# Score banks seeded by ScalarE's copy, four expert chunks weighed ahead of the second norm, and the output product behind the next group's first scores

## The chip, the cores and the metric

One core of one Trainium2 chip runs the whole computation. The metric is the device time of one execution in microseconds (us); the times given are those of several executions of the same program, and one further execution was taken with the hardware profiler.

## What is computed

One layer of cross attention and one layer of experts over 16 sequences of 128 tokens with 128 features, in float32:

```python
# attention: 16 heads of 8 features, ALiBi-like bias per head
scores = einsum(Q, K) / sqrt(8) + m[h] * softplus(1000 + |i - j|)
x = x + softmax(scores) @ V @ Wo.T + bo          # Q from layernorm(x), K and V from ctx
# experts: 16 with 64 hidden features, the best 2 per token, and one shared with 128
xf = layernorm(x)
probs = softmax(xf @ Wr); cw = probs of the best two, else 0
routed = sum_e cw[:, e] * ((silu(xf @ Wg[e]) * (xf @ Wu[e])) @ Wd[e])
x = x + routed + (silu(xf @ Sg) * (xf @ Su)) @ Sd
```

## The kernel before

The 16 sequences are taken in NG = 8 groups of NB = 2 sequences (T = 256 tokens). The five engines run programs of their own, written out by hand, that meet at semaphores: the order of the lines in each `step` is the order in which that engine works, and a wait holds up everything that is behind it on its engine. `step(f, a, p, q, abuf)` does four things at once: the experts of group f, the attention of group a = f + 1, the query and key projections of group p = f + 2, and the first norm of group q = f + 3. `run_steps` calls it for f = 0, in a hardware loop for f = 1 to 4, and for f = 5 and 6, where first q and then p fall away. `first` comes before it, and the experts of group 7 are a tail of their own.

Attention. `scores(a, b, g, buf)` computes for sequence b of the group the scores of four heads (group g of NHG = 4) into the PSUM bank `ps_s[g % 2]`; VectorE's `row_max` takes the row maxima. The maxima are split in two float16 parts (`max_high`, a cast, and `max_low`), transposed (`shift_T`), and put back as extra rows of the operands. `scores_T` then computes the scores a second time, transposed and shifted, ScalarE takes their exponential, and `weigh_values`, `values_T`, `attention_T` and `project_out` finish. For the maximum only heads 0 to 3 (g = 0) get their bias. Before the change `scores` starts that bank with one matmul of a distance table and a table of slopes:

```python
if g == 0:
    mm(bank[:], dist16[:], slope_hi[:, 0:HG, :], start=True, stop=False, skip_group_check=True)
```

The second pass has the same bias made once (`bias_T`) and copied into its banks, by ScalarE (`seed_first`) and VectorE (`seed`).

Second norm. `residual1` adds the output product to x, VectorE takes mean and variance (`norm2_stats`, `norm2_mean`), GpSimd's `inverse_deviation2(a, b)` makes the inverse deviation `rstd2` and the offset `nmr2` for one sequence, ScalarE's `norm2` writes x2n, TensorE transposes it (`expert_in_T`), ScalarE and VectorE split it into `x2_hi` and `x2_lo`.

Experts. The hidden features are NCH = 9 chunks of 128: chunks 0 to 7 are the 16 experts, chunk 8 is the shared one. `up(f, c)` computes gate and up products of a chunk in one of two PSUM banks (six matmuls), ScalarE's `tanh`, VectorE's `gate` and `hidden` make the hidden values; `up(f, c)` waits for `hidden` of chunk c - 2. The router's softmax and top two are `router`, `router_max`, `router_shift`, `router_exp` and `route(f, 0..6)`, which end in the weights `cw`. They are transposed, copied (`weights_copy`), written to DRAM and read back replicated over the partitions as `crep` by four DMAs (`spread_weights`, on SyncE's queue; two DMAs for chunks 0 to 3, two for 4 to 7). GpSimd's `weigh_experts(f, pair, buf)` multiplies two chunks by `crep`; it waits for the half of `crep` that holds them. `down(f, chunks, ...)` multiplies the weighed chunks by wd, mostly one step later (`late_down`), and `residual2` adds the result. In the tail VectorE weighs two of group 6's chunks itself (`weigh_late`).

## Time and profile before

| | us |
|---|---|
| median of 3 runs (lowest, highest) | 233.81 (232.51, 236.1) |
| profiled execution | 234.2 |
| its span, first to last instruction | 232.4 |

| engine | busy, us | share of the span |
|---|---|---|
| TensorE matmul (PE) | 214.3 | 92% |
| TensorE weight load (PEld) | 176.3 | 76% |
| VectorE (DVE) | 176.2 | 76% |
| ScalarE (ACT) | 118.9 | 51% |
| GpSimd (POOL) | 74.1 | 32% |

The mean granted clock of TensorE is 0.992 of full speed. Seven steps follow one another, of 24 to 25 us each. Times in a timeline are counted from the start of the span. A row of the timeline may stand for several instructions (x8), and a row's duration runs from the first start to the last end, with matmuls overlapping the next. In brackets stands how long the engine sat idle ahead of the row, and what ended it. A tile's name in the trace can be that of another that lies in the same place: `x_all` is also x1_all, `x_hi` and `x_lo` are x2_hi and x2_lo, `ve` and `nmr` are ve2 and nmr2 in the rows shown, `stats` are those of norm1 where two stand together.

### The profile page before, as it was taken

To read this page: it belongs to the slowest core of one execution; us is meant where nothing else is said; L and a number is where in the kernel's file an instruction comes from. 1 tells how busy PE (TensorE), PEld (TensorE's weight loads), DVE (VectorE), ACT (ScalarE), POOL (GpSimd) and SP (SyncE) were. 2 spreads that over 40 slices of the span, in tenths; PEclk is the share of its full clock that TensorE was granted. 3 is DMA by queue.
4 is the path that set the end of the run, shared out by engine and by line. 5 is a ranking of instruction groups with operands and counts; after the bars stand their busy time and mean duration, and the time that the engine had idled before them with its cause. 6 is when DMAs were issued, how large, how long until landed. Compare 5 with 4: busy or idle time off the path is not lost.

```text
span 232.4 us, 6077 instructions
## 1 busy us (share of the span) xinstructions
PE 214.3 (92%) x1938; PEld 176.3 (76%) x1938; DVE 176.2 (76%) x612; ACT 118.9 (51%) x283; POOL 74.1 (32%) x178
## 2 busy tenths in 40 slices
PE   2979876979999999999999999999999999989995
PEld 2767454866888878977897779878897789868884
DVE  4589646895799769986799579967985797664891
ACT  8467546276344754374436643663457335763310
POOL 2520025000680139111941086106800590046000
PEclk9999999799999999999999999999999999999999
DMA  4564288134303280327032621434124600350000
GB/s 158 155 112 151 80 125 295 59 93 119 68 19 88 59 200 3 104 52 188 16 103 49 150 53 56 89 95 116 37 72 97 158 0 4 95 116 0 1 25 23
DMA packets 13079, 20.24 MB, mean 87 GB/s; under 512 B 2800, under 2 KB 9440, under 8 KB 12544
## 3 DMA queue, kind: packets, MB, share of 16 engines
q1 hardware_dynamic: 12624, 18.77, 32.2%
q10 hardware_dynamic: 432, 1.19, 1.5%
q8 instruction: 12, 0.20, 0.4%
q14 instruction: 11, 0.09, 0.1%
HBM read 16.03 MB, written 3.78 MB: 85 GB/s over the span
## 4 chain that ended last, share of the span: by engine, by line
PE 53%; issue 14%; DVE 13%; DMA 9%; POOL 4%; ACT 3%; SPq 2%; DVEq 0%; ACTq 0%; POOLq 0%
PE ps_up L526 10%; PE ps_m L554 8%; PE ps_pv L459 5%; PE ps_up L531 4%; PE ps_st L440 4%; DVE nmax L978 4%; DMA stacks_sb<-qk_dram 4%; PE ps_s L382 3%; PE ps_pv L466 3%; POOL hid L1325 2%; DVE tg L1082 2%; PE ps_m L481 2%; DMA wd_sb<-in_wd 2%; PE ps_up L323 2%; DMA qk_dram<-qk_parts 2%
## 5 line engine op out<-in xcount | busy, mean ns | idle before, releaser
L978 DVE TENSOR_REDUCE nmax<-ps_s 128x4 f32<-128x512 f32 x64 | 42.7, 683 | 2.7 <-PE ps_s L382 2.1
L750 ACT ACTIVATE probs<-ps_st 128x512 f32<-128x512 f32 x64 | 36.8, 591 | 11.1 <-PE ps_st L440 10.7
L802 ACT ACTIVATE th<-ps_up 128x256 f32<-128x256 f32 x72 | 27.7, 384 | 26.9 <-PE ps_up L531 26.3
L554 PE MATMUL ps_m<-wd_sb,hid 128*128 128x128 f32 x288 | 40.3, 278 | 0.2 <-DVE hid L1224 0.2
L1082 DVE SCALAR_TENSOR_TENSOR tg<-th,ps_up 128x256 f32<-128x256 f32 x72 | 29.8, 414 | 13.2 <-ACT th L802 12.7
L1325 POOL TENSOR_TENSOR hid<-hid,crep 128x256 f32<-128x256 f32 x54 | 37.7, 728 | 0.2 <-issue 0.2
L554 PEld LDWEIGHTS ps_m<-wd_sb,hid 128*128 128x128 f32 x288 | 36.2, 191 | 1.1 <-DVE hid L1224 0.4
L1088 DVE TENSOR_TENSOR hid<-tg,ps_up 128x256 f32<-128x256 f32 x72 | 29.7, 413 | 1.0
L526 PE MATMUL ps_up<-x_hi,wg_hi 128*128 128x256 f32 x72 | 26.3, 365 | 1.4 <-ACT x_hi L783 1.0
L1289 POOL TENSOR_TENSOR ve<-mv,eps_sb 128x1 f32<-128x1 f32 x16 | 3.0, 189 | 70.5 <-DVE mv L1029 70.5
L440 PE MATMUL ps_st<-stacks_sb 98*128 98x128 f16 x256 | 24.9, 220 | 0.7 <-DMA stacks_sb<-nmT 0.5
L1281 POOL TENSOR_TENSOR ve<-mv,eps_sb 128x2 f32<-128x2 f32 x8 | 1.5, 194 | 65.7 <-DVE mv L939 65.7
L440 PEld LDWEIGHTS ps_st<-stacks_sb 98*128 98x128 f16 x256 | 17.4, 97 | 5.9 <-issue 1.8
L382 PE MATMUL ps_s<-stacks_sb 96*128 96x128 f16 x256 | 20.9, 222 | 0.2 <-DVE nmax L978 0.2
L531 PE MATMUL ps_up<-x_lo,wg_hi 128*128 128x256 f32 x72 | 20.6, 286 | 0.0
L526 PE MATMUL ps_up<-x_hi,wu_lo 128*128 128x256 f32 x72 | 20.5, 285 | 0.0
L531 PE MATMUL ps_up<-x_lo,wu_hi 128*128 128x256 f32 x72 | 20.4, 284 | 0.0
L526 PE MATMUL ps_up<-x_hi,wu_hi 128*128 128x256 f32 x72 | 20.4, 283 | 0.0
L526 PE MATMUL ps_up<-x_hi,wg_lo 128*128 128x256 f32 x72 | 20.3, 282 | 0.0
L382 PEld LDWEIGHTS ps_s<-stacks_sb 96*128 96x128 f16 x256 | 17.4, 99 | 3.6 <-DVE nmax L978 0.9
L459 PE MATMUL ps_pv<-probs,v_aug 128*32 128x384 f32 (+1 forms) x256 | 17.1, 385 | 0.5 <-ACT probs L750 0.5
L526 PEld LDWEIGHTS ps_up<-x_hi,wg_hi 128*128 128x128 f32 x72 | 13.8, 192 | 4.5 <-issue 1.6
(148 smaller groups left out, 436.4 us busy)
## 6 DMA issues: line engine op xcount, KB each, us to landing
crep<-cw_dram SPq DMA_DIRECT2D x28, 256.0 KB, 4.6
stacks_sb<-qk_dram SPq DMA_DIRECT2D x32, 128.0 KB, 3.3
qk_dram<-qk_parts SPq DMA_DIRECT2D x16, 128.0 KB, 1.8
out_y<-x_all SPq DMA_DIRECT2D x8, 128.0 KB, 4.5
wg_sb<-in_wgT ACTq DMA_DIRECT2D x1, 576.0 KB, 3.4
wu_sb<-in_wuT ACTq DMA_DIRECT2D x1, 576.0 KB, 5.0
wd_sb<-in_wd SPq DMA_DIRECT2D x1, 576.0 KB, 4.3
x_all<-in_x SPq DMA_DIRECT2D x2, 256.0 KB, 4.2
```

The costliest lines, as they stand in the source:

```text
L382: last = mm(bank[:, o:o + P], qs[buf][0:ZROWS, h, b * P:(b + 1) * P], ks[buf][0:ZROWS, h, b * P:(b + 1) * P], start=(g > 0), stop=True, sk ...
L440: last = mm(bank[:, o:o + P], ks[buf][:, h, b * P:(b + 1) * P], qs[buf][:, h, b * P:(b + 1) * P], start=first, stop=True, skip_group_check ...
L459: last = mm(ps_pv[32 * c:32 * c + 32, r * 3 * P:(r * 3 + n) * P], v_aug[:, b, r, c, :], probs[:, b, h * P:(h + n) * P], start=True, stop=T ...
L526: mm(ps_up[c % 2][:, k, :], w[:, c, :], x2_hi[:], start=(k == 0 and n == 0), stop=False, skip_group_check=True)
L531: last = mm(ps_up[c % 2][:, k, :], hi[:, c, :], x2_lo[:], start=False, stop=True, skip_group_check=True)
L554: last = mm(ps_dn[:, b * P:(b + 1) * P], hid[:, buf, c, b * P:(b + 1) * P], wd_sb[:, c, :], start=(c == 0 and b == 0), stop=(c == SHARED), ...
L750: fn(probs[:, b, g * HG * P:(g + 1) * HG * P], scores_bank(a, g)[:], ACT.Exp).then_inc(exp_sb, 1)
L802: fn(th[:, c % 2, :], ps_up[c % 2][:, 0, :], ACT.Tanh, scale=0.5).then_inc(tanh_sb, 1)
L978: v.tensor_reduce(nmax[:, b, HG * g:HG * g + HG], ps_s[g % 2][:].rearrange("p (h j) -> p h j", h=HG), AX_X, ALU.max, negate=True).then_inc ...
L1082: v.scalar_tensor_tensor(out=tg[:, c % 2, :], in0=th[:, c % 2, :], scalar=1.0, in1=ps_up[c % 2][:, 0, :], op0=ALU.add, op1=ALU.mult).then_ ...
L1088: v.tensor_tensor(hid[:, buf, c, :], tg[:, c % 2, :], ps_up[c % 2][:, 1, :], ALU.mult).then_inc(hid_sb, 1)
L1325: g.tensor_tensor(hid[:, buf, c, :], hid[:, buf, c, :], crep[:, c, :], ALU.mult).then_inc(hc_sb, 1)
```

## The change

It consists of four parts. ScalarE's new `seed_scores` copies `bias_T` into `ps_s[0]`, once for each sequence, in place of the slope matmul, and signals `seeds_sb`; `scores` then waits for that, and adds on top (`start` is set only for the first head of a group g > 0). TensorE's `project_out(a, 1)` goes from the end of a step to behind `scores(a, 0, 0)` of the next, and the down chunks move: 0 to 3 ahead of the third score group, 4 and 5 behind the transpose of x2n, 6 and 7 one by one later. GpSimd weighs chunks 0 and 1 ahead of the first `inverse_deviation2` and chunks 2 and 3 between the two. ScalarE's and VectorE's orders follow: `norm2(f, 0)` at the head of the step, the query and key copies between the two `norm2`, `qk_low(p, 1)` ahead of `x2_low`, `row_max(a, 1, 2)` behind `hidden(f, 2)`, `norm1_stats` and `norm1` later. In the tail VectorE weighs chunks 4 and 5 in place of 2 and 3.

```diff
                         pe.wait_ge(act_pads, 3)
                 elif b == 0 and g == 1:
                     pe.wait_ge(v_sb, a + 1)
-                else:
+                elif g > 0 or at_start(a):
                     pe.wait_ge(max_sb, n - 1)
-                if g == 0:
+                if g == 0 and not at_start(a):
+                    pe.wait_ge(seeds_sb, 2 * a - 1 + b)
+                elif g == 0:
                     mm(bank[:], dist16[:], slope_hi[:, 0:HG, :], start=True, stop=False, skip_group_check=True)
                 for h in range(HG * g, HG * g + HG):
                     o = (h - HG * g) * P
                     last = mm(bank[:, o:o + P], qs[buf][0:ZROWS, h, b * P:(b + 1) * P],
                               ks[buf][0:ZROWS, h, b * P:(b + 1) * P],
-                              start=(g > 0), stop=True, skip_group_check=True)
+                              start=(g > 0 and h == HG * g), stop=True, skip_group_check=True)
                 last.then_inc(s_mm, 1)
...
-                    elif by_dve and 2 <= c < 2 + by_dve:
-                        pe.wait_ge(hv_sb, c - 1)
+                    elif by_dve and 4 <= c < 4 + by_dve:
+                        pe.wait_ge(hv_sb, c - 3)
                     else:
-                        pe.wait_ge(hc_sb, SHARED * f + c + 1 - by_dve)
+                        pe.wait_ge(hc_sb, SHARED * f + c + 1 - (by_dve if c > 4 else 0))
...
                 scores(a, 0, 0, abuf)
+                project_out(f, 1)
                 scores(a, 0, 1, abuf)
                 if p is not None:
                     project_q(p)
                     project_k(p)
-                late_down(0)
-                late_down(1)
+                late_down(0, 1, 2, 3)
                 scores(a, 0, 2, abuf)
                 scores(a, 0, 3, abuf)
                 expert_in_T(f)
-                late_down(2)
+                late_down(4, 5)
                 up(f, 0)
                 up(f, 1)
                 scores(a, 1, 0, abuf)
...
                 shift_T(a, 0)
                 router(f)
                 up(f, 2)
-                late_down(3)
-                late_down(4)
                 scores(a, 1, 2, abuf)
                 scores(a, 1, 3, abuf)
                 up(f, 3)
-                late_down(5)
+                late_down(6)
                 scores_T(a, 0, 0, abuf)
                 scores_T(a, 0, 1, abuf, f=f)
-                late_down(6)
                 late_down(7)
                 shift_T(a, 1)
                 second_half(f, a, p, q, abuf)
...
-                project_out(a, 1)
...
+            project_out(f, 1)
             keep_clock(6, ps_st[1][:, 0:P])
-            down(f - 1, (0, 1), 1 - last, f)
-            down(f - 1, (2, 3), 1 - last, by_dve=2)
+            down(f - 1, range(4), 1 - last, f)
+            down(f - 1, (4, 5), 1 - last, by_dve=2)
             expert_in_T(f)
             keep_clock(5, ps_st[1][:, 0:P])
             up(f, 0)
             router(f)
             up(f, 1)
             up(f, 2)
-            down(f - 1, (4,), 1 - last, by_dve=2)
             up(f, 3)
-            down(f - 1, (5,), 1 - last, by_dve=2)
+            down(f - 1, (6,), 1 - last, by_dve=2)
             up(f, 4)
-            down(f - 1, (6,), 1 - last, by_dve=2)
             weights_T_twice(f)
             up(f, 5)
...
+            def seed_scores(a, b):
+                act.wait_ge(max_sb, 2 * NHG * a + (NHG - 1 if b else -1))
+                if isinstance(a, int) and a == 1 and b == 0:
+                    act.wait_ge(bias_sb, 2)
+                fn(ps_s[0][:], bias_T[:, 0, :], ACT.Copy).then_inc(seeds_sb, 1)
...
                 attention_copy(0, 0)
                 values_copy(0, 1)
+                seed_scores(1, 0)
                 attention_copy(0, 1)
                 x_T(2)
-                norm2(0, 0)
                 act.wait_ge(s_wd, 16)
                 fn(wd_sb[:], wd_sb[:], ACT.Copy, scale=0.5).then_inc(wd_half, 1)
 
             def step(f, a, p, q, abuf):
+                norm2(f, 0)
+                if p is not None: qk_high(p, 1)
+                if p is not None: qk_high(p, 0)
                 norm2(f, 1)
-                if p is not None: qk_high(p, 1)
                 x2_high(f)
-                if p is not None: qk_high(p, 0)
+                seed_scores(a, 1)
...
                 values_copy(a, 1)
+                if p is not None: seed_scores(p, 0)
                 attention_copy(a, 1)
                 if q is not None: x_T(q)
                 tanh(f, 8)
-                norm2(a, 0)
...
                 row_max(a, 0, 2)
+                if p is not None: qk_low(p, 1)
                 x2_low(f)
                 row_max(a, 0, 3)
                 max_high(a, 0)
+                if p is not None: qk_low(p, 0)
+                max_low(a, 0)
                 gate(f, 0)
-                max_low(a, 0)
                 hidden(f, 0, 1 - abuf)
-                if p is not None: qk_low(p, 1)
                 row_max(a, 1, 0)
-                if p is not None: qk_low(p, 0)
                 gate(f, 1)
                 row_max(a, 1, 1)
                 hidden(f, 1, 1 - abuf)
                 router_max(f)
-                row_max(a, 1, 2)
                 router_shift(f)
                 gate(f, 2)
                 hidden(f, 2, 1 - abuf)
+                row_max(a, 1, 2)
+                route(f, 0)
                 row_max(a, 1, 3)
                 max_high(a, 1)
-                route(f, 0)
+                route(f, 1)
                 max_low(a, 1)
-                route(f, 1)
                 route(f, 2)
                 second_half(f, a, p, q, abuf)
 
                 route(f, 3)
                 hidden(f, 3, 1 - abuf)
                 route(f, 4)
-                if q is not None: norm1_stats(q)
                 route(f, 5)
                 route(f, 6)
                 gate(f, 4)
-                if q is not None: norm1_mean(q)
+                if q is not None: norm1_stats(q)
                 hidden(f, 4, 1 - abuf)
                 seed(a, 0)
+                if q is not None: norm1_mean(q)
                 seed(a, 1)
                 gate(f, 5)
-                if q is not None: norm1(q)
                 hidden(f, 5, 1 - abuf)
                 if not at_start(f): residual2(f - 1)
+                if q is not None: norm1(q)
...
-            weigh_late(2)
-            weigh_late(3)
+            weigh_late(4)
+            weigh_late(5)
...
-                    for pair in range(1, PAIRS):
+                    for pair in range(2, PAIRS):
                         weigh_experts(f - 1, pair, abuf)
                 if a is not None:
                     add_bo(a)
                 if q is not None:
                     inverse_deviation1(q)
                 if a is not None:
+                    if f is not None:
+                        weigh_experts(f, 0, 1 - abuf)
                     inverse_deviation2(a, 0)
                     if f is not None:
-                        weigh_experts(f, 0, 1 - abuf)
+                        weigh_experts(f, 1, 1 - abuf)
                     inverse_deviation2(a, 1)
 
             g.memset(neg_half[:], -0.5).then_inc(own, 1)
             pool.wait_ge(own, 6)
             step(None, 0, 1, 2, 0)
             run_steps(pool, step)
-            for pair in range(2, PAIRS):
-                weigh_experts(NG - 2, pair, (NG - 2) % 2)
+            pool.wait_ge(s_crep[1], 32 * (NG - 2) + 32)
+            weigh_experts(NG - 2, PAIRS - 1, (NG - 2) % 2)
```

GpSimd in the step with f = 5, before the change, from the rest of the previous group's chunks to the second deviation (`hid x6` are three pairs, `ve2` to `nmr2` one `inverse_deviation2`):

```order
L1325 TENSOR_TENSOR hid<-hid,crep 128x256 x6
L1307 TENSOR_TENSOR xb<-x_all,bo_rep 128x128 x2
L1277 TENSOR_TENSOR pool_carrier<-neg_half 128x1
L1318 COPY ctx_g<-ctx_all 128x256
L1289 TENSOR_TENSOR ve2<-mv2,eps_sb 128x1
L1290 TENSOR_TENSOR minus<-zero,mv2 128x1
L1294 TENSOR_TENSOR rstd2<-ve2,neg_half 128x1
L1297 TENSOR_TENSOR nmr2<-minus,rstd2 128x1
L1325 TENSOR_TENSOR hid<-hid,crep 128x256 x2
```

The same place after the change:

```order
L1330 TENSOR_TENSOR hid<-hid,crep 128x256 x4
L1312 TENSOR_TENSOR xb<-x_all,bo_rep 128x128 x2
L1282 TENSOR_TENSOR pool_carrier<-neg_half 128x1
L1323 COPY ctx_g<-ctx_all 128x256
L1330 TENSOR_TENSOR hid<-hid,crep 128x256 x2
L1294 TENSOR_TENSOR ve2<-mv2,eps_sb 128x1
L1295 TENSOR_TENSOR minus<-zero,mv2 128x1
L1299 TENSOR_TENSOR rstd2<-ve2,neg_half 128x1
L1302 TENSOR_TENSOR nmr2<-minus,rstd2 128x1
L1330 TENSOR_TENSOR hid<-hid,crep 128x256 x2
```

One pair moved ahead of the first deviation, and another to between the two; two pairs are left for the next step in place of three.

TensorE at the start of the step with f = 6, before the change (`ps_m<-wT,attnT` is `project_out`, `ps_s` are scores, `ps_m<-wd_sb` down chunks of two matmuls each, `ps_st0<-ident,x2n` is `expert_in_T`):

```order
L481 MATMUL ps_m<-wT,attnT 128x128
L379 MATMUL ps_s0<-slope_hi,dist16 128x512
L382 MATMUL ps_s0<-stacks_sb 128x128 x4
L382 MATMUL ps_s1<-stacks_sb 128x128 x4
L554 MATMUL ps_m<-wd_sb,hid 128x128 x4
L382 MATMUL ps_s0<-stacks_sb 128x128 x4
L382 MATMUL ps_s1<-stacks_sb 128x128 x4
L487 MATMUL ps_st0<-ident,x2n 128x128 x2
L554 MATMUL ps_m<-wd_sb,hid 128x128 x2
L526 MATMUL ps_up0<-x2_hi,wg_hi 128x256
```

The same place after the change:

```order
L384 MATMUL ps_s0<-stacks_sb 128x128 x4
L483 MATMUL ps_m<-wT,attnT 128x128
L384 MATMUL ps_s1<-stacks_sb 128x128 x4
L556 MATMUL ps_m<-wd_sb,hid 128x128 x8
L384 MATMUL ps_s0<-stacks_sb 128x128 x4
L384 MATMUL ps_s1<-stacks_sb 128x128 x4
L489 MATMUL ps_st0<-ident,x2n 128x128 x2
L556 MATMUL ps_m<-wd_sb,hid 128x128 x4
L528 MATMUL ps_up0<-x2_hi,wg_hi 128x256
```

The slope matmul is gone, the output product stands behind the first score group, and four chunks stand ahead of the transpose, two behind it (two and one before).

VectorE in the step with f = 5, after the change, from the third row maximum to the first gate (before it, the first `qk_parts` row stood behind `hid`, between the maxima of the next sequence):

```order
L983 TENSOR_REDUCE nmax<-ps_s0 128x4
L966 SCALAR_TENSOR_TENSOR qk_parts<-ps_st1,bqk_sb,qk_parts 128x256
L1040 TENSOR_TENSOR x2_lo<-ps_st0,x2_hi 128x256
L983 TENSOR_REDUCE nmax<-ps_s1 128x4
L989 CAST nsplit<-nmax 128x16
L966 SCALAR_TENSOR_TENSOR qk_parts<-ps_st1,bqk_sb,qk_parts 128x256
L993 TENSOR_TENSOR nsplit<-nmax,nsplit 128x16
L1087 SCALAR_TENSOR_TENSOR tg<-th,ps_up0 128x256
```

One query/key low half moved ahead of x2_lo.

## Rows read from the trace of the kernel before

**Rows 1.** The page's busy times: us, share of the span, instructions
```profile
PE 214.3 (92%) x1938; PEld 176.3 (76%) x1938; DVE 176.2 (76%) x612; ACT 118.9 (51%) x283; POOL 74.1 (32%) x178
```
**Rows 2.** TensorE's timeline, 134 to 160 us: start, us, engine, line, operation
```profile
134.42 0.38 PE L329 MATMUL ps_st<-ident,xn 128*128 128x128 f32 x2
134.95 0.49 PE L481 MATMUL ps_m<-wT,attnT 128*128 128x128 f32 x2
135.28 0.38 PE L379 MATMUL ps_s<-slope_hi,dist 128*128 128x512 f16 x1
135.49 0.61 PE L382 MATMUL ps_s<-stacks_sb 96*128 96x128 f16 x8
...
136.86 1.05 PE L554 MATMUL ps_m<-wd_sb,hid 128*128 128x128 f32 x8
137.75 0.61 PE L382 MATMUL ps_s<-stacks_sb 96*128 96x128 f16 x8
138.36 0.44 PE L487 MATMUL ps_st<-ident,x2n 128*128 128x128 f32 x2
...
139.43 0.38 PE L526 MATMUL ps_up<-x_hi,wg_hi 128*128 128x256 f32 x1 [0.18 <-ACT x_hi L783]
...
159.63 0.38 PE L481 MATMUL ps_m<-wT,attnT 128*128 128x128 f32 x1
```
**Rows 3.** GpSimd's timeline in the same step
```profile
134.06 0.19 POOL L1289 TENSOR_TENSOR ve<-mv,eps_sb 128x1 f32<-128x1 f32 x1 [7.54 <-DVE mv L1029]
...
135.22 1.41 POOL L1325 TENSOR_TENSOR hid<-hid,crep 128x256 f32<-128x256 f32 x2
136.60 0.18 POOL L1289 TENSOR_TENSOR ve<-mv,eps_sb 128x1 f32<-128x1 f32 x1
...
137.64 4.17 POOL L1325 TENSOR_TENSOR hid<-hid,crep 128x256 f32<-128x256 f32 x6
```
**Rows 4.** ScalarE's timeline in the same step
```profile
137.82 0.49 ACT L776 ACTIVATE x2n<-x_all,nmr,rstd 128x128 f32 x1 [1.94 <-POOL nmr L1297]
...
144.01 0.60 ACT L757 ACTIVATE ps_st<-bias_T 128x512 f32<-128x512 f32 x1
```
**Rows 5.** VectorE's timeline in the same step
```profile
139.43 0.42 DVE L1035 TENSOR_TENSOR x_lo<-ps_st,x_hi 128x256 fp32r<-128x256 f32 x1 [0.39 <-ACT x_hi L783]
...
140.48 0.67 DVE L984 CAST nsplit<-nmax 128x16 f16<-128x16 f32 x1
...
142.09 0.47 DVE L961 SCALAR_TENSOR_TENSOR qk_parts<-ps_st,bqk_sb,qk_parts 128x256 f16<-128x256 f32 x1
...
147.05 0.17 DVE L984 CAST nsplit<-nmax 128x16 f16<-128x16 f32 x1
...
148.58 0.48 DVE L931 BATCH_NORM_STATS2 stats<-x_all 128x6 f32 x2
...
149.41 0.22 DVE L1075 TENSOR_TENSOR cw<-pr,rest 128x32 f32<-128x32 f32 x1
```
**Rows 6.** Instructions on crep, two short stretches: duration in ns, start; landing in us
```profile
L258 SPq DMA_DIRECT2D crep<-cw_dram x1: 531/531/531, 129.3 to 129.3; - x1
...
DMA to landing us min/median/max: 4.7/4.7/4.7
...
L258 SPq DMA_DIRECT2D crep<-cw_dram x1: 536/536/536, 154.2 to 154.2; - x1
...
DMA to landing us min/median/max: 4.0/4.0/4.0
```
**Rows 7.** ScalarE's timeline in the first step
```profile
38.99 0.48 ACT L776 ACTIVATE x2n<-x_all,nmr,rstd 128x128 f32<-128x128 f32 x1
```
**Rows 8.** VectorE's timeline in the step with f = 6
```profile
187.75 0.42 DVE L1035 TENSOR_TENSOR x_lo<-ps_st,x_hi 128x256 fp32r<-128x256 f32 x1 [0.18 <-ACT x_hi L783]
...
193.02 0.69 DVE L978 TENSOR_REDUCE nmax<-ps_s 128x4 f32<-128x512 f32 x1 [0.98 <-PE ps_s L382]
...
197.29 0.22 DVE L1075 TENSOR_TENSOR cw<-pr,rest 128x32 f32<-128x32 f32 x1
```

More of the change, by code:

```diff
@@ L196, in xattn_moe_kernel @@
         bias_mm, bias_sb = sem("bias_mm"), sem("bias_sb")
-        seed0_sb, seed1_sb = sem("seed0_sb"), sem("seed1_sb")
+        seed0_sb, seed1_sb, seeds_sb = sem("seed0_sb"), sem("seed1_sb"), sem("seeds_sb")
         nmr2_sb, minus_sb, hv_sb = sem("nmr2_sb"), sem("minus_sb"), sem("hv_sb")
@@ L594, in first @@
                 project_x(2)
-                project_out(0, 1)
             def step(f, a, p, q, abuf):
@@ L839, in step, with second_half @@
                 shift_copy(a, 1)
-                second_half(f, a, q)
-            def second_half(f, a, q):
+                second_half(f, a, p, q)
+            def second_half(f, a, p, q):
                 exponential(a, 0, 1)
@@ L898, in _ @@
             fn(select_r[:], select[:], ACT.Copy).then_inc(select_sb, 1)
+            norm2(f, 0)
             norm2(f, 1)
@@ L1221, in weigh_late @@
             def weigh_late(c):
-                dve.wait_ge(s_crep[0], 32 * (f - 1) + 32)
+                dve.wait_ge(s_crep[1], 32 * (f - 1) + 32)
                 dve.wait_ge(hid_sb, NCH * (f - 1) + c + 1)
```

## The prediction, made before the changed kernel was run

> **Reading the profile.** I read the busy shares first, then one step of the loop on TensorE, and then GpSimd, ScalarE, VectorE and the DMA queue in that same step. TensorE is busy 92% of the span [rows 1]. That says "TensorE bound", but a matmul's row overlaps the next one, so only the spacing of starts tells where TensorE stood still. In the step that begins near 134 us [rows 2]: the slope matmul that seeds a score bank holds TensorE for 0.21 us (135.28 to 135.49). Two transposes need 0.28 at most, and behind those at 134.42 the output product starts only at 134.95: 0.25 are lost on the copy of attnT. Eight down matmuls (two chunks) take 0.89 (136.86 to 137.75), so one chunk 0.44. Between 138.36 and 139.43 stand a transpose pair and one chunk, 0.28 + 0.44 of 1.07: 0.35 are lost on x2_hi. The whole step takes 24.68 (134.95 to 159.63). VectorE meanwhile has hardly a gap from x2_lo at 139.43 until the routing weights cw at 149.41 [rows 5]. So there are two nearly equal limits: TensorE's order, and a chain through VectorE, the DMA queue and GpSimd.
>
> **That chain in the kernel before.** cw is done at 149.41 + 0.22 = 149.63 [rows 5]. Its transpose goes to DRAM and is broadcast back as crep, whose first half is two DMAs. For the routing of the step before, the second of them was issued at 129.3 and landed 4.7 later, so the first half was there at C = 134.0; for this one it is issued at 154.2 and lands 4.0 later, the next C is 158.2, 8.6 behind cw [rows 6]. Weighing experts waits for C. Before the change nothing hung on it: GpSimd did the first rows' inverse deviation from 134.06, weighed chunks 0 and 1 from 135.22, did the second rows' from 136.60, and from 137.64 weighed the other six [rows 3].
>
> **GpSimd's new order.** Chunks 0 and 1 now come ahead of the first inverse deviation, 2 and 3 between the two. The prices [rows 3]: a pair 1.38 (135.22 to 136.60), the first deviation 1.16 (134.06 to 135.22), the second 1.04 (136.60 to 137.64). From C: pair until 135.38, deviation until 136.54, pair until 137.92, deviation until 138.96. Its inputs from VectorE, ready by 134.06 and 136.60, are not late. So nmr2 for the second rows comes 1.32 later than at 137.64. Queued behind the wait for crep on GpSimd are both deviations, and behind them wait ScalarE's x2n, TensorE's transpose, x2_hi, x2_lo and every up product. At the distances of before (137.64 to 139.43 is 1.79 [rows 3, 5]) VectorE's x2_lo starts at 140.75.
>
> **TensorE.** Two slope matmuls go per step, 14 in the run: 14 x 0.21 = 3.0. The output product stands behind the first score group, so the 0.25 go. Down chunks 0 to 3 come ahead of the transpose and 4 and 5 behind it: the 0.35 are filled. With two chunks more and a slope matmul less ahead of it, TensorE reaches the transpose at 138.36 + 0.89 - 0.21 = 139.04 at the latest. x2n, started on ScalarE at 137.82 for the transpose at 138.36, 0.72 behind GpSimd's 137.64 [rows 2 to 4], is now there at 138.96 + 0.72 = 139.68. TensorE stands 0.64 or more: what was saved here is a wait again. Chunks 4 and 5 are weighed 0.70 and 1.40 behind 138.96, so the first up product starts near 141.0 (139.43 before).
>
> **ScalarE.** Each new seeding copy costs 0.60 [rows 4] (its like at 144.01). One lies in the wait for attn's transpose; the other follows x2_hi and is done by 141.2, while TensorE, with two up products first, wants the bank at 142.4. I count nothing; without that cover it would be up to 0.6 a step. The moved x2n and query/key copies lie in the 1.94 that ScalarE waits ahead of 137.82.
>
> **VectorE.** From x2_lo to cw it took 149.63 - 139.43 = 10.20. One query/key low half (142.09, 0.40 with the overlap of rows) is now ahead of x2_lo, in its wait. The statistics of norm1 (148.58, 0.48 busy, 0.40 with the overlap) come behind cw. The cast at 140.48 took 0.67, its like at 147.05 took 0.17; I take these 0.50 as gone. That leaves 8.90, with 0.05 for waits 8.95 [rows 5]. cw ends at 140.75 + 8.95 = 149.70, against 149.63: it starts 1.32 later and is 1.25 shorter. TensorE has three chunks less (1.33) ahead of cw's transpose and waits there instead. Behind cw nothing changes. The steady step is thus the loop from C to C, 15.7 to cw and 8.6 from there (9.3 with the slower landing of 4.7): 24.3 to 25.0, and 24.68 was the step before the change.
>
> **Ends of the run.** First step: ScalarE's second x2n stood at 38.99, right behind the long copy of wd_sb [rows 7]; now the first x2n and two query/key copies of 0.4 stand between, so x2_hi comes 1.2 later. VectorE's shorter way gives 1.25 back. I take 0, with bounds -0.6 and +1.2. The step with f = 6 has no query/key and no norm1 work: 187.75 to 197.29 + 0.22, 9.76, of which 0.98 went on a score group of TensorE [rows 8]. Two chunks are gone from ahead of that group, but x2_lo is 1.3 later: +0.5. The other steps: +0.1 in all, an estimate, since 0.07 is what the worked one loses. Tail: two chunks fewer between the up products, 0.88, of which I take 0.5, since TensorE also waited there for VectorE; GpSimd's order costs about 0.1.
>
> **The sum.** The profiled execution took 234.2 us, span 232.4, 1.8 around it. Steps +0.6, first step 0, tail +0.1 - 0.5: together +0.2, so 234.4. The median of the runs is 233.81, 0.4 below the profiled one: 234.0.
>
> **The skill against a row.** The cast at 140.48 (0.67) fell into GpSimd's weighing of six chunks, 137.64 to 141.81; that at 147.05 (0.17) did not [rows 3, 5]. The Trainium skill, "SBUF — State Buffer", § Who interferes with whom, says that GpSimd and a VectorE cast share a port pair as an exclusive lock, so that whichever comes second waits until the other's instruction ends. By that rule, with which these two rows agree, it matters when the cast falls, and the 0.50 that I took as gone may come back; rival 2 is what that gives.
>
> **Rivals.** (1) Faster: the chain is looser than I count (crep lands earlier, or VectorE needs under 8.3), and TensorE's savings show. They are 0.42 + 0.25 + 0.35 a step, and some 0.35 more ahead of cw's transpose: 1.4. Over six steps 8.4: 225.6; half of it gives 229.8. For it speaks the 92% [rows 1]; against it that C at 134.0 lies level with GpSimd's first start at 134.06, so there is no slack. (2) The cast still waits for GpSimd. From C the new order weighs until 138.96 + 2.78 = 141.74 and then adds the bias; the cast falls at 140.75 + 1.05 = 141.80, as far behind x2_lo as in rows 5 (139.43 to 140.48). Half a microsecond in each of six steps: 237.0. (3) Slower than before: VectorE's stretch isn't shortened, because up, tanh, gate and hidden follow one another through three engines. The place is x2_lo to cw, where the light step took 9.76 [rows 8]. If that holds, six steps get 0.8 longer, 4.8: 238.8. It decides from 9.7 on. Against it: 0.98 of the 9.76 is a wait that the new order takes away. (4) The change doesn't do what it says: ScalarE's seed comes too late for its scores. It has 1.2 to spare; 0.3 a step would be 235.8. I count it with (2).
>
> **Chances.** Forecast (within 1% of 234.0) 0.57; rival 1 0.18, three quarters of it beyond 2%; rivals 2 and 4 0.15; rival 3 0.10. A measurement of this kernel tells about 2% (4.7 us) from no change: faster 0.14, same 0.75, slower 0.11. The unknown costs: first step -0.6 to +1.2, cast 0 to +3.0, VectorE's stretch 8.3 to 9.7 (-3.9 to +4.5 over six steps). The range, 229.8 to 238.0, takes in half of rival 1 and all of rival 2.
>
> **What would show it.** Right: GpSimd's first weighing of a step starts with the landing of crep, ahead of its deviation; nmr2 of the second rows comes 5.0 behind C (3.7 before); TensorE stands at the transpose of x2n, and VectorE about 1 us ahead of x2_lo; x2_lo to cw takes about 9; the steps stay at 24.3 to 25.0. Wrong: steps near 23.5 with TensorE never standing for x2n; or steps over 25, with the cast at 0.6 or the gates waiting for tanh.

## The result

The changed kernel takes 237.16 us in the median of 20 runs (235.44 to 240.05), the kernel before, run beside it, 234.22 (232.51 to 236.15). The ratio is 1.0123, with a 95% interval of 1.0098 to 1.0148: slower by 1.2%, which a measurement that tells 2% from nothing calls the same. 234.0 was forecast, with a range of 229.8 to 238.0. The profiled execution took 238.3 (span 236.5), 1.1 over the median, so its terms come out somewhat large.

The page of the changed kernel: busy times, the clock over 40 slices, and GpSimd's costliest group.

```profile
PE 215.3 (91%) x1924; PEld 177.8 (75%) x1924; DVE 176.5 (75%) x612; ACT 126.8 (54%) x297; POOL 74.0 (31%) x178
...
PEclk9999999579999999999999999999999999999999
...
L1330 POOL TENSOR_TENSOR hid<-hid,crep 128x256 f32<-128x256 f32 x54 | 37.9, 728 | 60.9 <-DMA crep<-cw_dram 60.5
```

TensorE is as busy as in [rows 1]. The last row is what is new: GpSimd's weighing waits 60.5 us for crep, in seven steps; before the change this group waited 0.2 in all. And two slices of the clock read 5 and 7.

The step that begins near 138 us, on TensorE, as in [rows 2]:

```profile
137.97 0.49 PE L483 MATMUL ps_m<-wT,attnT 128*128 128x128 f32 x2
...
139.44 2.46 PE L556 MATMUL ps_m<-wd_sb,hid 128*128 128x128 f32 x16
141.74 0.61 PE L384 MATMUL ps_s<-stacks_sb 96*128 96x128 f16 x8
142.86 0.44 PE L489 MATMUL ps_st<-ident,x2n 128*128 128x128 f32 x2 [0.52 <-ACT x2n L778]
...
144.26 0.29 PE L528 MATMUL ps_up<-x_hi,wg_lo 128*128 128x256 f32 x1
144.38 0.28 PE L528 MATMUL ps_up<-x_hi,wu_hi 128*128 128x256 f32 x1
```

GpSimd's timeline in the same step, as in [rows 3]:

```profile
137.24 1.41 POOL L1330 TENSOR_TENSOR hid<-hid,crep 128x256 f32<-128x256 f32 x2 [6.41 <-DMA crep<-cw_dram]
...
139.72 1.41 POOL L1330 TENSOR_TENSOR hid<-hid,crep 128x256 f32<-128x256 f32 x2
...
142.00 0.19 POOL L1302 TENSOR_TENSOR nmr<-minus,rstd 128x1 f32<-128x1 f32 x1
```

ScalarE's, as in [rows 4]:

```profile
142.32 0.49 ACT L778 ACTIVATE x2n<-x_all,nmr,rstd 128x128 f32 x1 [1.20 <-POOL nmr L1302]
...
143.70 0.60 ACT L759 ACTIVATE ps_s<-bias_T 128x512 f32<-128x512 f32 x1
```

VectorE's, as in [rows 5]:

```profile
143.92 0.43 DVE L1040 TENSOR_TENSOR x_lo<-ps_st,x_hi 128x256 fp32r<-128x256 f32 x1 [0.68 <-ACT x_hi L785]
...
144.98 0.39 DVE L989 CAST nsplit<-nmax 128x16 f16<-128x16 f32 x1
...
151.00 0.17 DVE L989 CAST nsplit<-nmax 128x16 f16<-128x16 f32 x1
...
152.89 0.21 DVE L1080 TENSOR_TENSOR cw<-pr,rest 128x32 f32<-128x32 f32 x1
```

The loop is there as worked out. GpSimd's first weighing starts as crep lands (137.24), and its last nmr2 is done at 142.00 + 0.19 = 142.19, 5.0 behind it. x2n follows at 142.32, TensorE stands 0.52 us for it (142.86), and VectorE stands 0.68 for x2_hi ahead of x2_lo at 143.92. The output product at 137.97 stands between the score groups. The seed at 143.70 is done at 144.30, and in the whole trace TensorE never waits for one.

### The profile page after: what moved, and what is told of

Its sections match the earlier page's. It is cut to its first block, busy times and chain, and to the rows that moved or that the text cites. A ratio compares the mean times of both kernels' runs of the same rounds, so it can differ in the third digit from the quotient of the medians.

```text
span 236.5 us, 6068 instructions
## 1 busy us (share of the span) xinstructions
PE 215.3 (91%) x1924; PEld 177.8 (75%) x1924; DVE 176.5 (75%) x612; ACT 126.8 (54%) x297; POOL 74.0 (31%) x178
## 4 chain that ended last, share of the span: by engine, by line
PE 27%; DMA 26%; DVE 18%; issue 9%; POOL 8%; ACT 7%; SPq 3%; DVEq 0%; ACTq 0%; POOLq 0%
DMA crep<-cw_dram 11%; DVE nmax L983 7%; DMA cw_dram<-cwT 7%; PE ps_up L528 6%; POOL hid L1330 5%; PE ps_m L556 5%; DMA stacks_sb<-qk_dram 4%; DVE tg L1087 3%; PE ps_up L533 3%; ACT x2n L778 2%; DVE hid L1093 2%; PE ps_up L323 2%; DMA wd_sb<-in_wd 2%; PE ps_s L384 2%; SPq L258 2%
## 5 line engine op out<-in xcount | busy, mean ns | idle before, releaser
L1330 POOL TENSOR_TENSOR hid<-hid,crep 128x256 f32<-128x256 f32 x54 | 37.9, 728 | 60.9 <-DMA crep<-cw_dram 60.5
L746 ACT ACTIVATE probs<-ps_st 128x512 f32<-128x512 f32 x64 | 36.8, 592 | 10.6 <-PE ps_st L442 10.2
L556 PE MATMUL ps_m<-wd_sb,hid 128*128 128x128 f32 x288 | 41.1, 282 | 0.2 <-DVE x_all L1022 0.2
L528 PE MATMUL ps_up<-x_hi,wg_hi 128*128 128x256 f32 x72 | 26.9, 373 | 1.0 <-DVE hid L1093 0.6
L384 PE MATMUL ps_s<-stacks_sb 96*128 96x128 f16 x256 | 23.0, 226 | 0.8 <-DVE nmax L983 0.6
L528 PE MATMUL ps_up<-x_hi,wg_lo 128*128 128x256 f32 x72 | 20.8, 288 | 0.0
L778 ACT ACTIVATE x2n<-x_all,nmr,rstd 128x128 f32<-128x128 f32 (+1 forms) x16 | 7.9, 491 | 15.8 <-POOL nmr L1302 15.8
```

Source lines behind the costliest of these rows:

```text
L384: last = mm(bank[:, o:o + P], qs[buf][0:ZROWS, h, b * P:(b + 1) * P], ks[buf][0:ZROWS, h, b * P:(b + 1) * P], start=(g > 0 and h == HG * g ...
L528: mm(ps_up[c % 2][:, k, :], w[:, c, :], x2_hi[:], start=(k == 0 and n == 0), stop=False, skip_group_check=True)
L556: last = mm(ps_dn[:, b * P:(b + 1) * P], hid[:, buf, c, b * P:(b + 1) * P], wd_sb[:, c, :], start=(c == 0 and b == 0), stop=(c == SHARED), ...
L746: fn(probs[:, b, g * HG * P:(g + 1) * HG * P], scores_bank(a, g)[:], ACT.Exp).then_inc(exp_sb, 1)
L1330: g.tensor_tensor(hid[:, buf, c, :], hid[:, buf, c, :], crep[:, c, :], ALU.mult).then_inc(hc_sb, 1)
```

## Where the time went

GpSimd's timeline gives the landing of crep in each of the seven steps; the first and the last:

```profile
62.21 1.42 POOL L1330 TENSOR_TENSOR hid<-hid,crep 128x256 f32<-128x256 f32 x2 [6.04 <-DMA crep<-cw_dram]
...
209.40 1.42 POOL L1330 TENSOR_TENSOR hid<-hid,crep 128x256 f32<-128x256 f32 x2 [14.48 <-DMA crep<-cw_dram]
```

Between them are 147.19 us. Before the change nothing waited for these landings; there they are issue plus landing time of the DMA rows, as in [rows 6], for the first step:

```profile
L258 SPq DMA_DIRECT2D crep<-cw_dram x1: 606/606/606, 54.8 to 54.8; - x1
...
DMA to landing us min/median/max: 4.6/4.6/4.6
```

And for the last:

```profile
L258 SPq DMA_DIRECT2D crep<-cw_dram x1: 597/597/597, 200.6 to 200.6; - x1
...
DMA to landing us min/median/max: 4.7/4.7/4.7
```

So 59.4 and 205.3, 145.9 apart. The span's +4.1 is thus +2.7 ahead of the first landing (59.4 to 62.14; the weighing begins 0.07 behind it), +1.3 over six steps, and +0.1 in the tail (27.2 against 27.1). Two thirds lie in the first step, to which I had given 0. The split depends somewhat on the marker: by the end of cw (51.10 and 197.51 before, 53.25 and 201.93 after, from VectorE's timelines) it is +2.1, +2.3 and -0.3, because crep landed 8.9 us behind the first cw in place of 8.3, and 7.4 behind the last in place of 7.8. By either, half of the loss or more lies in the first step, one of seven. There ScalarE's timeline in the changed kernel:

```profile
37.77 1.16 ACT L826 ACTIVATE wd_sb<-wd_sb 128x1152 f32<-128x1152 f32 x1 [1.51 <-DMA wd_sb<-in_wd]
38.84 0.48 ACT L778 ACTIVATE x2n<-x_all,nmr,rstd 128x128 f32<-128x128 f32 x1
39.22 0.81 ACT L734 ACTIVATE qk_parts<-ps_st,bqk_sb 128x256 f16<-128x256 f32 x2
39.93 0.49 ACT L778 ACTIVATE x2n<-x_all,nmr,rstd 128x128 f32<-128x128 f32 x1
41.20 0.38 ACT L785 ACTIVATE x_hi<-ps_st 128x256 fp32r<-128x256 f32 x1 [0.78 <-PE ps_st L489]
```

TensorE's in the same stretch:

```profile
40.47 0.69 PE L489 MATMUL ps_st<-ident,x2n 128*128 128x128 f32 x2 [1.63 <-ACT x2n L778]
41.63 0.58 PE L528 MATMUL ps_up<-x_hi,wg_hi 128*128 128x256 f32 x1 [0.47 <-ACT x_hi L785]
42.01 0.41 PE L528 MATMUL ps_up<-x_hi,wg_lo 128*128 128x256 f32 x1
42.22 0.41 PE L528 MATMUL ps_up<-x_hi,wu_hi 128*128 128x256 f32 x1
```

The second x2n comes at 39.93, not at 38.99 [rows 7]. TensorE stands 1.63 us for it and 0.47 for x2_hi; and from 42.01 on the same matmuls start every 0.21 us that start every 0.12 in the step above (144.26, 144.38). The busy times by stretch (start and end of the stretch, its length, each engine's busy time, and last the granted clock, the share of the DMA engines and GB/s), in the changed kernel:

```profile
41.00:44.00 3.00, 2.53 (x12) 2.37 (x12) 1.94 (x6) 1.26 (x3) 0.00 (x0) 0.50 0.22 66
44.00:47.00 3.00, 3.00 (x19) 2.59 (x18) 2.52 (x6) 0.65 (x2) 0.00 (x0) 0.50 0.14 44
47.00:51.00 4.00, 4.00 (x26) 3.75 (x26) 2.38 (x7) 1.22 (x4) 0.00 (x0) 0.55 0.29 68
```

The same stretches in the kernel before:

```profile
41.00:44.00 3.00, 3.00 (x18) 2.63 (x17) 1.96 (x7) 0.77 (x2) 0.00 (x0) 0.50 0.00 0
44.00:47.00 3.00, 3.00 (x29) 2.68 (x28) 3.00 (x8) 1.14 (x3) 0.00 (x0) 0.95 0.37 112
47.00:51.00 4.00, 2.83 (x26) 2.00 (x24) 3.86 (x24) 2.72 (x7) 0.00 (x0) 1.00 0.29 67
```

0.50 is the lower of TensorE's two levels, 1.2 GHz for 2.4. Before, TensorE had stood 1.06 and 0.47 us at the same place, and the clock was at half from 40.9 us for 3.4; now it is from 40.4 us, at the end of the stop of 1.63, for 10.2, though TensorE is hardly idle in them. The profiled execution is one of the worse ones. The mean clocks of the 20 timed ones are 0.992 or 0.993 in six, 0.984 or 0.985 in six, 0.977 or 0.978 in six and 0.971 in two; the traces of this case with 3.4, 6.8 and 10.2 us at half clock have means of 0.992 to 0.993, 0.985 and 0.978. None of the 20 kept its clock.

## The experiments

Three numbers describe a step, all from starts in a timeline: from the output product to x2_lo, from x2_lo to the end of cw, and from there to the next output product. Before the change, 134.95, 139.43, 149.63 and 159.63 [rows 2, 5]: 4.48 + 10.20 + 10.00 = 24.68. "Landing to landing" is the mean of the six distances of crep. The kernel before was run again beside each group of four kernels: 233.77 us (24 runs) beside the first, 234.38 (30) beside the second, 234.01 (33) beside the third, which was taken on another chip. Differences between groups are less sure than those within one.

**The chunk order undone.** GpSimd weighs one pair between the deviations again, TensorE's chunks and the tail stand as before; seeds, output product and the orders of ScalarE and VectorE stay changed. Of the edit, GpSimd's part:

```diff
                 if a is not None:
-                    if f is not None:
-                        weigh_experts(f, 0, 1 - abuf)
                     inverse_deviation2(a, 0)
                     if f is not None:
-                        weigh_experts(f, 1, 1 - abuf)
+                        weigh_experts(f, 0, 1 - abuf)
                     inverse_deviation2(a, 1)
```

> The changed kernel with the expert chunks in their old places again (GpSimd: first deviation, pair 0, second deviation, three pairs; TensorE: chunks 0 and 1, transpose, 2, then 3 and 4, 5, 6 and 7; VectorE weighs 2 and 3 in the tail). Seeds, output product, ScalarE's and VectorE's orders stay changed. Theory L (the loop cw, DRAM, crep, GpSimd's two pairs, second norm, x2_lo, cw sets the step): nmr2 of the second rows comes 3.7 us behind crep's landing in place of 5.0, the steps fall from 24.9 to about 23.7, seven of them give 8, 229 to 231 us. Rival V (VectorE's own stretch from x2_lo to cw and TensorE's order set the step, GpSimd's order is free): within 1 us of the changed kernel, 236 to 238.

Measured: 235.73 (235.11 to 238.29, 4 runs), ratio 1.0118 [1.0045, 1.0191]. nmr2 of the second rows now comes 3.6 to 4.5 behind crep's landing, near L's 3.7, but neither L's step nor its total came: landing to landing is 24.41. Rival V's 236 to 238 was missed by 0.3. Half clock lasted 6.8 us here, so the loss of the first step was still in it.

**The first step undone.** ScalarE's order of before, in the first step alone.

```diff
                 x_T(2)
+                norm2(0, 0)
                 act.wait_ge(s_wd, 16)
...
+                if at_start(f):
+                    norm2(f, 1)
+                    qk_high(p, 1)
+                    x2_high(f)
+                    qk_high(p, 0)
+                else:
...
-                if p is not None: qk_low(p, 1)
+                if p is not None and not at_start(f): qk_low(p, 1)
                 x2_low(f)
+                if at_start(f): qk_low(p, 1)
```

> The changed kernel, with only the first step's order put back: the first x2n ahead of the copy of wd_sb, the second right behind it and the query and key copies after it, x2_lo ahead of the low halves. Theory F (the first step lost 3 us of the profiled 4.1, by x2_hi coming 1.2 later and by TensorE standing long enough to lose its full clock for 10 us in place of 3.4): 234 to 235 us, crep of the first step lands near 59.5 to 60 as before the change, in place of 62.4. Rival (the first step's delay is taken up by the loop behind it, whose steps get shorter by as much): 236.5 to 237.5.

Measured: 234.15 (233.20 to 236.81), 1.0022 [0.9981, 1.0063], no different from before. The first landing falls from 62.1 to 59.1, landing to landing stays at 24.45. All of the loss that can be measured sits in the first step's order. The interval reaches to 1.0063, or 1.5 us, so it leaves room for the loss over six steps: landing to landing was 24.32 before the change and 24.53 after it.

**Both undone.** The two edits above together; of TensorE's part that was not shown:

```diff
-                late_down(0, 1, 2, 3)
+                late_down(0)
+                late_down(1)
                 scores(a, 0, 2, abuf)
                 scores(a, 0, 3, abuf)
                 expert_in_T(f)
-                late_down(4, 5)
+                late_down(2)
```

> Both: old chunk order and old first step, with ScalarE's seeds, the later output product and the new orders of VectorE kept. L and F add up: 227 to 229 us, clearly faster than before the change (234.2). L alone 230; F alone 234.5; neither 237.

Measured: 234.42 (232.97 to 235.35), 1.0001 [0.9966, 1.0037]. Missed by over 5 us: with the loop through GpSimd gone, nothing was won. GpSimd's timeline shows what its first deviation now waits for:

```profile
134.11 0.19 POOL L1308 TENSOR_TENSOR ve<-mv,eps_sb 128x1 f32<-128x1 f32 x1 [6.24 <-DVE mv L1047]
```

It is VectorE's mean and variance, not crep. And VectorE's timeline says where the time went:

```profile
139.48 0.42 DVE L1053 TENSOR_TENSOR x_lo<-ps_st,x_hi 128x256 fp32r<-128x256 f32 x1
...
148.95 0.21 DVE L1093 TENSOR_TENSOR cw<-pr,rest 128x32 f32<-128x32 f32 x1
...
149.95 0.48 DVE L949 BATCH_NORM_STATS2 stats<-x_all 128x6 f32 x2
...
150.67 0.69 DVE L1015 COPY ps_st<-bias_T 128x512 f32<-128x512 f32 x1
```

TensorE's output products:

```profile
135.01 0.49 PE L483 MATMUL ps_m<-wT,attnT 128*128 128x128 f32 x2
...
159.71 0.48 PE L483 MATMUL ps_m<-wT,attnT 128*128 128x128 f32 x2
```

4.47 + 9.68 + 10.55 = 24.70. VectorE's stretch to cw is 0.5 shorter than before, and the one from cw to the output product 0.5 longer: the statistics of norm1 (149.95) now stand ahead of the seeds (the first at 150.67) on which TensorE waits.

**The seeds alone**, put on the kernel before (seed_scores in place of the slope matmul, ahead of the first tanh and of attention_copy).

```diff
                 x2_high(f)
+                seed_scores(a, 1)
                 if p is not None: qk_high(p, 0)
```

> The kernel before the change with ScalarE's seeds for the score bank as its only change (14 slope matmuls of 0.21 us gone from TensorE). If TensorE's order bounds the steps: 3 us less, 231 us. If VectorE's queue bounds them as much (it has hardly a gap from x2_lo to cw): 233 to 234.5, and TensorE's waits grow by what the matmuls took.

Measured: 235.5 (233.15 to 237.51), 1.0088 [1.005, 1.0126], yet the profiled execution had a span of 231.4, at full clock. The range of 233 to 234.5 was missed by 1.0. Half clock doesn't explain it: the five of the nine runs with a mean clock of 1.0 took 233.15, 234.43, 234.56, 234.87 and 235.5. Inconclusive, and taken up again below.

**Chunks later** on top of both undone: TensorE's chunks 4 to 7 behind the second pass's scores (an added wait of the DMA queue for the last weighing keeps crep from being overwritten).

```diff
                 up(f, 2)
-                late_down(3)
-                late_down(4)
...
-                late_down(5)
+                late_down(3)
                 scores_T(a, 0, 0, abuf)
                 scores_T(a, 0, 1, abuf, f=f)
-                late_down(6)
-                late_down(7)
+                late_down(4, 5)
...
                 up(f, 4)
+                if not at_start(f): down(f - 1, (6,), abuf)
                 scores_T(a, 0, 2, abuf)
```

> As e3 (old GpSimd order, old first step), with TensorE's down chunks later: 0 and 1, transpose, 2, then 3 behind the fourth up product, 4 and 5 behind the second transposed score group, 6 behind up product 4, 7 with 8; none is left between up product 2 and the score groups behind it (crep's rewriting waits for the weighing). Theory N (e3 shows a second loop, through the second norm, VectorE's stretch from x2_lo to cw at 9.7 and TensorE's from cw to the output product at 10.5, that is as long as the loop through crep): x2_lo to cw falls to about 9.1, cw to the output product stays 10.5, the steps go from 24.7 to about 24.1, 230 to 232 us. Rival T (TensorE's total order bounds the steps, wherever the chunks stand): as e3, 234.

Measured: 235.41 (235.1 to 238.16), 1.0054 [1.0015, 1.0093]. x2_lo to cw stays at 9.68, so it isn't TensorE's chunks that set it, and cw to the output product grows to 10.75. So N's forecast for the chunks fell; the loop that N describes is tested again below. Rival T's 234 didn't come either.

**TensorE kept at work in the changed kernel**: 14 idle transposes ahead of the first step's expert_in_T, 6 behind it, their results unused.

```diff
+                if at_start(f): keep_clock(14)
                 expert_in_T(f)
+                if at_start(f): keep_clock(6)
```

> The changed kernel with 20 idle transposes in the first step (14 ahead of the transpose of x2n, 6 behind it), where TensorE stood 1.63 and 0.78 us and then ran at half clock for 10 us. Theory F1 (most of the first step's 3 us is the longer half clock, which the standing brings): crep of the first step lands near 60 in place of 62.4, 234 to 235 us in place of 237.2. Rival F2 (the 1.2 us by which x2_hi is late is what costs, through VectorE's chain): no better than 236.5.

Measured: 234.87 (233.97 to 235.31), 1.0005 [0.9976, 1.0035]. By stretch, in the order of the rows above:

```profile
41.00:44.00 3.00, 3.00 (x30) 2.73 (x28) 2.50 (x8) 1.84 (x5) 0.00 (x0) 1.00 0.23 67
44.00:47.00 3.00, 3.00 (x30) 2.71 (x30) 2.93 (x9) 1.25 (x5) 0.00 (x0) 1.00 0.51 134
```

The clock never falls, and the first weighing starts at 59.21 for 62.21.

**The same in the kernel before**, with `keep_clock(9)` and `keep_clock(4)` at these two places.

> The kernel before the change with 13 idle transposes at the same place (9 and 4), where it ran at half clock for 3.4 us. By F1 the 3.4 us at half clock cost up to 1.7: 232 to 233 us. By F2 nothing: 233.8 to 234.2.

Measured: 233.36 (232.95 to 234.08), 0.9965 [0.9942, 0.9987]. Half clock was worth 1.0 us before the change (234.38 to 233.36) and 2.3 after it (237.16 to 234.87, between two groups of runs; by the two ratios to the kernel before, 2.8). At full clock the changed kernel is 1.5 behind, and by the landings 1.3 of this is the first step: 59.15 against 57.83. The two traces take it apart. x2_lo starts 1.5 later (41.44 against 39.95), cw ends only 0.6 later (50.29 against 49.68), so VectorE's shorter way does give 0.9 back. Behind cw 0.7 is lost again, on SyncE's queue, in the trace of the changed kernel with transposes:

```profile
49.87 1.92 SPq L244 DMA_DIRECT2D stacks_sb<-qk_dram  x2
51.84 0.42 SPq L252 DMA_DIRECT2D cw_dram<-cwT  x1
```

The two reads ahead of the write of the weights took 1.92 us of the queue, where they took 0.87 in the kernel before with its transposes (from 48.79, the write at 50.56). The weights were ready at 51.14. This is one execution of each, and the 1.92 has no cause that I can show.

**Chunks later, and transposes**, the fifth kernel with 9 and 4 of them in the first step.

```diff
+                if at_start(f): keep_clock(9)
                 expert_in_T(f)
+                if at_start(f): keep_clock(4)
```

> e5 with 13 idle transposes in the first step. N and F1 together: 228.5 to 231 us; F1 alone: 233; N alone: 230 to 232; neither: 234.

Measured: 235.82 (234.88 to 237.27), 1.0075 [1.0037, 1.0114]. Missed; the step is that of the chunks put later, and in the profiled execution half clock came at 94.7 us instead, for 3.4. I have no cause for that: no gap of TensorE in the 6 us ahead is over 0.32.

**Both undone, the transposes, and the statistics behind the seeds.** This is the point that the third experiment had raised.

```diff
                 gate(f, 4)
-                if q is not None: norm1_stats(q)
                 hidden(f, 4, 1 - abuf)
                 seed(a, 0)
-                if q is not None: norm1_mean(q)
                 seed(a, 1)
+                if q is not None: norm1_stats(q)
+                if q is not None: norm1_mean(q)
```

> The kernel with both undone (GpSimd's and TensorE's chunk order, and the first step), TensorE kept at work in the first step by idle transposes, and VectorE's statistics of the first norm put behind the two seeds. Theory Q (VectorE's queue between cw and the output product gives back 0.4 to 0.5 us a step, since the statistics stand ahead of the seed for which TensorE waits): cw to output product falls from 10.5 to 10.0 or 10.1, steps from 24.6 to 24.2, six steps 2.5 less, the whole 231.0 to 232.0. Rival R (the statistics only show elsewhere: a later first norm, or a later second norm): steps stay at 24.6 or more, 233.5 to 234.5.

Measured: 232.38 (231.97 to 232.94), 0.9929 [0.9899, 0.9959]: the fastest of all, 1.6 below the kernel before. VectorE's timeline:

```profile
137.79 0.42 DVE L1055 TENSOR_TENSOR x_lo<-ps_st,x_hi 128x256 fp32r<-128x256 f32 x1
...
147.26 0.21 DVE L1095 TENSOR_TENSOR cw<-pr,rest 128x32 f32<-128x32 f32 x1
...
148.71 1.28 DVE L1017 COPY ps_st<-bias_T 128x512 f32<-128x512 f32 x2
149.90 0.47 DVE L951 BATCH_NORM_STATS2 stats<-x_all 128x6 f32 x2
```

TensorE's output products:

```profile
133.31 0.49 PE L483 MATMUL ps_m<-wT,attnT 128*128 128x128 f32 x2
...
157.75 0.49 PE L483 MATMUL ps_m<-wT,attnT 128*128 128x128 f32 x2
```

4.48 + 9.68 + 10.28 = 24.44. Theory Q holds, at 0.27 a step where 0.4 to 0.5 was expected, and the total is 0.4 above its range. Some 1.0 of the 1.6 is what the transposes gave the kernel before too; against the seeds alone with transposes (232.86, below) this kernel is 0.5 faster.

**The same with GpSimd's and TensorE's chunk order of the change kept.**

> The changed kernel with its first step's order undone, TensorE kept at work in the first step, and VectorE's statistics behind the seeds, but with GpSimd's chunks still ahead of the second norm. Theory L (the loop through crep and GpSimd sets the step by itself): the seeds do not matter, C to C stays at 24.6 to 25.0 and the whole at 233.0 to 234.5, while the kernel beside it without that loop gets faster. Rival Q alone: this one gains 2 us as well and comes to 231.5 or 232.

Measured: 234.89 (233.72 to 235.26), 1.0017 [0.999, 1.0045]. This pair differs in the chunk order alone, of GpSimd, of TensorE and in the tail: 2.5 us. The total is 0.4 above L's range. VectorE's timeline of this kernel:

```profile
140.26 0.42 DVE L1049 TENSOR_TENSOR x_lo<-ps_st,x_hi 128x256 fp32r<-128x256 f32 x1 [0.68 <-ACT x_hi L787]
...
149.24 0.21 DVE L1089 TENSOR_TENSOR cw<-pr,rest 128x32 f32<-128x32 f32 x1
```

TensorE's output products:

```profile
134.69 0.49 PE L483 MATMUL ps_m<-wT,attnT 128*128 128x128 f32 x2
...
159.46 0.49 PE L483 MATMUL ps_m<-wT,attnT 128*128 128x128 f32 x2
```

5.57 + 9.19 + 10.01 = 24.77. The output product to x2_lo is 5.57, since it waits for crep (GpSimd's first weighing begins at 133.55, behind an idle time of 5.00 that the landing ends), and what VectorE saves on the way is waited away. That is theory L, and it holds once the other loop is shorter.

**The output product alone**, on the kernel before with its transposes.

```diff
                 scores(a, 0, 0, abuf)
+                project_out(f, 1)
                 scores(a, 0, 1, abuf)
...
                 if q is not None: project_x(q)
-                project_out(a, 1)
```

> The kernel before with the output product alone moved behind the next group's first score group, and TensorE kept at work in the first step. Theory N (the loop output product, second norm, x2_lo, cw, output product sets the step): the move makes the output product up to 0.4 later and the steps 0.1 to 0.3 longer: 234.0 to 235.5 against 233.4 of the same kernel without the move. Rival T (TensorE's order sets it): the 0.25 us lost on the attention copy are filled, six steps give 1.5: 232.0.

Measured: 233.83 (233.49 to 234.8), 1.0007 [0.9983, 1.003]; 0.5 slower than the kernel without the move, which was measured in the second group, on the other chip. The 0.25 us on the attention copy were no gain: cw to the output product got 0.13 longer, the output product to x2_lo 0.12 shorter. N's direction, below its range.

**The seeds alone, with the transposes.**

> The kernel before with ScalarE's seeds alone, and TensorE kept at work in the first step. If the 235.5 of the seeds alone came from stretches of half clock in the timed runs, this one comes to 231.5 to 232.5 with a spread under 1 us, steps of 24.4. If the seeds themselves cost time (ScalarE's copies ahead of the first tanh), it stays at 234.5 or more.

Measured: 232.86 (232.34 to 233.43), 0.9949 [0.9925, 0.9974]. So the copies as such cost nothing that shows; why the seeds alone, without transposes, took up to 235.5 at a mean clock of 1.0 stays open. Against the kernel before with its transposes, in the other group, they gain 0.5 us, not the 3.0 of fourteen slope matmuls. The traces agree: six steps from output product to output product take 146.17 us, and 146.70 in the kernel before (60.85 to 207.55).

## Why the prediction was right, and where not

**Right: the loop.** "nmr2 of the second rows comes 5.0 behind C" measured 5.0 in the six steps behind a landing (5.5 in the tail), TensorE stands for x2n (0.52 for a forecast 0.64), VectorE stands ahead of x2_lo, though 0.68 for "about 1". From landing to landing the first four steps take 24.8 to 25.2 for 24.3 to 25.0, the lighter two 24.2 and 23.0. That the savings turn into a wait holds, and the pair with the statistics behind the seeds shows it by 2.5 us.

**The term that failed: "I take 0" for the first step**, with bounds -0.6 and +1.2. It measured +2.7, beyond both bounds. I had the 1.2 that x2_hi comes later, and set VectorE's 1.25 against it. At full clock that set-off came in part (1.5 later at x2_lo, 0.6 at cw), but the first landing is 1.3 later, with the 0.7 on SyncE's queue. What I left out altogether is the rest, 1.4: half clock for 10 us in place of 3.4. The stretch at half clock stood in the trace of before, and I did not price it. With 2.7 there, the forecast would have been 236.7.

**The steps: +0.6, measured +1.3.** "x2_lo to cw 8.95" is 9.18, and the mis-sized part is "the cast at 140.48 took 0.67, its like at 147.05 took 0.17; I take these 0.50 as gone". It didn't go: the first cast of a step took 0.52, 0.39, 0.26, 0.39, 0.33 and 0.25 in the six steps (144.98 is one of 0.39), the second one 0.17. But nor is it worth its length. In the kernel before, the stretch took 10.20 to 10.25 where the cast took 0.67 or 0.71, and 10.03 in the one such step where it took 0.17; after the change, 9.18 with a cast of 0.26, 9.18 with one of 0.39 and 9.31 with the one of 0.52. So 0.2 of the 0.50 was to be had at most, which gives 9.25. Rival 2 has its wait and not its price; its 237.0 lies near the measured time, for another reason. The Trainium skill, "SBUF — State Buffer", § Who interferes with whom, has whichever comes second wait for the other's instruction: the lengths of the casts agree, since the second one of a step, outside the weighing, took 0.17 each time. One first cast inside the weighing also took 0.17, at 115.96 in the kernel before; it ended at 116.13, as GpSimd's fourth of six instructions from 113.29, one every 0.70, had just ended (116.07 by that spacing, an estimate).

**The tail: "+0.1 - 0.5", measured +0.1.** Its two terms can be told apart at the last x2_lo (211.90 before, 216.44 after, from VectorE's timelines). From the last landing to there it takes 7.1 for 6.6: GpSimd's order cost 0.5 where I had 0.1. From there to the end it takes 20.1 for 20.5: the two chunks fewer gave 0.4 of the 0.5. The other traces show the same. The four kernels with the new tail take 20.1, and the ten with the old one 20.5.

**Rival 1 (faster)** fell for the reason that stood against it, but that reason was only half: without the loop through crep nothing is won either, as both undone shows. A second loop of equal length lies beside it, from the output product through the second norm, x2_lo and VectorE's queue to cw, and back through TensorE. The prediction named two limits and worked out one. **Rival 3** fell: x2_lo to cw is 9.2, short of the 9.7 from which it decided. **Rival 4** fell: no wait of TensorE in the changed kernel's trace is for a seed.

The forecast, 3.2 below the median measured, lies within 2% of it, though not within the 1% that had a chance of 0.57, and the range holds it: in the steady step for the reasons given, in the first step by luck, since the range was wide for other terms.

## What to carry to other kernels

A loop of waits sets the step only as far as it is longer than the next one: write the step of each as a sum of two or three stretches (here 4.48 + 10.20 + 10.00), and see which sum a change shortens before counting what an engine saves. A stop of TensorE costs its own length and then, if half clock follows, it can cost as much again (here 1.0 us behind stops of 1.06 and 0.47, 2.3 behind 1.63 and 0.47): where the clock row of the profile dips, give the start-up a term of its own, and try idle transposes in the gap. Work that is moved out of one stretch of a queue lands ahead of something in the next; here it was a seed for which TensorE waits.

## What the hardware showed that I had not expected

Stops of 1.63 and 0.47 us came with half clock for 10.2 us, of 1.06 and 0.47 with 3.4. But the length of the stop alone doesn't settle it: with the chunk order undone stops of 1.89 and 0.47 came with 6.8 us, with the seeds alone stops of 1.05 and 0.47 with none. What is shown is that with the stop filled the clock stayed up here. Single executions of one program differ: of the 33 runs of the kernel before in the third group, those with a mean clock of 0.998 or more took 232.7 to 234.3, those with 0.991 to 0.993 took 233.9 to 235.7, and the one with 0.978 took 237.15. With the transposes in, the runs lie within 1.0 to 1.5 us in six of seven kernels (the seventh is the one with the chunks later), where those of the kernel before spread over 4.5.
